# The squares of 24 norms move from VectorE to ScalarE in a planned transformer kernel

## The diff under test

In the pieces `oproj`, `ocproj` and `down` ScalarE squares `X` into `SQR` with its square function, once VectorE's addition has ended; VectorE no longer squares there. The two squares ahead of the first layer stay on VectorE. In the planner's lists the three pieces get a shorter stage on VectorE and a new last stage of 0.62 on ScalarE, and the orders of all engines are planned anew with these lengths. The priorities are the same.

```diff
@@ in steps(b)
-                  (("oproj", b), [("pe", 0.87), ("dve", 1.39)], [("heads", b, 1)]),
+                  (("oproj", b), [("pe", 0.87), ("dve", 0.74), ("act", 0.62)], [("heads", b, 1)]),
...
-          (("ocproj", b), [("pe", 0.87), ("dve", 1.32)], [("heads", b, 2)]),
+          (("ocproj", b), [("pe", 0.87), ("dve", 0.7), ("act", 0.62)], [("heads", b, 2)]),
...
-    c += [(("down", b), [("pe", 3.44), ("dve", 1.32)], [("ffn", b, i) for i in range(FC)])]
+    c += [(("down", b), [("pe", 3.44), ("dve", 0.7), ("act", 0.62)], [("ffn", b, i) for i in range(FC)])]
@@ ScalarE, do(piece, l)
+                elif s in ("oproj", "ocproj", "down"):
+                    act.wait_ge(W.free(piece, l), W.read(piece, l))
+                    nc.scalar.activation(SQR[b][:, :], X[b][:, :], ACT.Square).then_inc(sq_ready[b], 1)
                 elif s == "ffn":
@@ VectorE, do(piece, l)
                     ins.then_inc(W.free(piece, l), 1)
-                    dve.wait_ge(W.free(piece, l), W.read(piece, l))
-                    squares(b)
                 elif s == "ffn":
```

## The computation

```python
def rmsnorm(x, w):
    return x * jax.lax.rsqrt(jnp.mean(x * x, axis=-1, keepdims=True) + EPS) * w
...
for l in range(N_LAYERS):
    h = rmsnorm(x, n1[l])
    ...
    x = x + o                       # oproj
    h2 = rmsnorm(x, n2[l])
    ...
    x = x + oc                      # ocproj
    h3 = rmsnorm(x, n3[l])
    x = x + jax.nn.silu(h3 @ Wg[l].T) * (h3 @ Wu[l].T) @ Wd[l].T    # down
return rmsnorm(x, nf)
```

## Where the time went without the edit

| what | value |
|---|---|
| median of 3 runs | 867.44 us (866.53 to 872.85) |
| profiled execution, its span | 865.19 us, 863.4 us |
| TensorE busy | 739.5 us (86%) |
| VectorE busy | 524.6 us (61%) |
| ScalarE busy | 407.2 us (47%) |
| the layers, and the tail behind them | to about 730 us, then to the end |

### Its profile

How to read it: one execution, slowest core, us unless ns; L and a number is a source line. 1 busy time by engine, 2 the same in 40 slices (tenths; PEclk the granted TensorE clock), 3 DMA queues, 4 the chain that set the end, 5 groups by cost and what they waited for, 6 DMA issues and landing times.

```text
span 863.4 us, 14508 instructions
## 1 busy us (share of the span) xinstructions
PE 739.5 (86%) x6032; PEld 342.8 (40%) x6034; DVE 524.6 (61%) x858; ACT 407.2 (47%) x547; POOL 60.8 (7%) x107
## 2 busy tenths in 40 slices
PE   4677899897788998977889998878899989899997
PEld 1424453333344433333444343334443325354443
DVE  4799943556969435579674355997734564742412
ACT  2107586452364864434657644255774536342200
POOL 4101100010110000110100001110000000000000
PEclk9759999999999999999999999999999999999999
DMA  3513311211130121211301303021022000000000
GB/s 105 166 31 121 131 41 47 63 53 50 53 95 30 43 70 37 80 35 45 92 30 44 101 4 103 12 80 38 32 69 62 20 25 17 1 1 0 1 12 12
DMA packets 30974, 44.26 MB, mean 51 GB/s; under 512 B 7076, under 2 KB 22948, under 8 KB 30654
## 3 DMA queue, kind: packets, MB, share of 16 engines
q1 hardware_dynamic: 26558, 31.91, 12.4%
q0 software_dynamic: 4352, 11.44, 4.3%
HBM read 12.48 MB, written 0.52 MB: 15 GB/s over the span
## 4 chain that ended last, share of the span: by engine, by line
PE 55%; DVE 27%; ACT 7%; issue 4%; DMA 4%; SPq 3%; POOL 0%; another core or an unknown queue 0%; ACTq 0%; DVEq 0%; POOLq 0%
DVE mx L1526 16%; PE wide L1077 11%; PE wide L1183 6%; PE wide L842 4%; ACT prob L1255 4%; PE wide L858 4%; PE wide L922 3%; PE wide L1191 3%; PE wide L923 3%; PE wide L1045 2%; PE wide L930 2%; PE wide L1013 2%; PE wide L1096 2%; DMA qstack<-part 2%; SPq L709 2%
## 5 line engine op out<-in xcount | busy, mean ns | idle before, releaser
L1526 DVE TENSOR_REDUCE mx<-wide 128x2 f32<-128x768 f32 (+4 forms) x240 | 234.5, 1031 | 87.4 <-PE wide L955 44.2
L1255 ACT ACTIVATE prob<-wide 128x1024 f32<-128x1024 f32 (+1 forms) x224 | 216.0, 1023 | 93.4 <-PE wide L1027 59.9
L949 PE MATMUL wide<-kstack,qstack 64*128 64x512 bf16 (+3 forms) x512 | 69.9, 329 | 27.7 <-DVE mx L1526 12.3
L1077 PE MATMUL wide<-prob,va 128*32 128x512 f32 (+3 forms) x1024 | 75.5, 435 | 10.7 <-ACT prob L1255 4.8
L1013 PE MATMUL wide<-qstack,kstack 64*128 64x384 bf16 (+3 forms) x512 | 64.0, 315 | 20.8 <-DVE mx L1526 19.1
L858 PE MATMUL wide<-ident_bf 128*128 128x512 bf16 x284 | 70.7, 388 | 5.0 <-issue 5.0
L1259 ACT ACTIVATE oa<-wide 128x512 f32<-128x512 f32 x64 | 38.4, 600 | 60.5 <-PE wide L1077 60.5
L955 PE MATMUL wide<-tri_q,ident_halves 64*128 64x128 bf16 (+2 forms) x704 | 62.8, 261 | 0.0
L1219 ACT ACTIVATE ra<-wide,eps 128x512 f32<-128x512 f32 x34 | 23.3, 684 | 72.7 <-PE wide L842 52.5
L1027 PE MATMUL wide<-tri_k,ident_halves 64*128 64x256 bf16 (+1 forms) x640 | 57.4, 259 | 0.0
L1183 PE MATMUL wide<-qstack,wv_t 128*128 128x512 f32 x128 | 56.0, 593 | 0.1
(11 more groups left out here) (198 smaller groups left out, 1000.5 us busy)
## 6 DMA issues: line engine op xcount, KB each, us to landing
qstack<-part SPq DMA_DIRECT2D x96, 128.0 KB
kstack<-part POOLq DMA_DIRECT2D x48, 128.0 KB, 2.7
od<-oa SPq DMA_DIRECT2D x16, 256.0 KB, 2.4
on<-oa POOLq DMA_DIRECT2D x16, 256.0 KB, 2.7
w<-in_w SPq DMA_DIRECT2D x4, 832.0 KB, 4.9
wv_t<-in_wv SPq DMA_DIRECT2D x1, 2048.0 KB, 10.6
w<-in_w SPq DMA_DIRECT2D x4, 320.0 KB, 2.8
w<-in_w SPq DMA_DIRECT2D x4, 256.0 KB, 3.5
```

The costliest lines, as they stand in the source:

```text
L949: pe.matmul(slot[:, o:o + keys], QST[b][r, i0 + k, t * P:(t + 1) * P], KST[b][r, i0 + k, 0:keys], start=(k == 0), stop=False, skip_group_c ...
L1077: mm = pe.matmul(W.at(u, l)[32 * j:32 * j + 32, kt * P:L], operand, probs, start=(kt == 0), stop=(kt == NT - 1 or s == "cvalues"))
L1255: nc.scalar.activation(PR[0:rows, E.buffer(piece, l), :], W.at(piece, l)[0:rows, :], ACT.Exp, scale=SCALE).then_inc(W.free(piece, l), 1)
L1526: v.tensor_reduce(MX[b][:, p, t, :, i:i + n], banks.rearrange("p a (h k) -> p a h k", k=k), AX.X, ALU.max).then_inc(W.free(piece, l), 1)
```

## Expected

No engine alone was taken to set the end: TensorE carried 55% of the chain, VectorE 27%, ScalarE 7%. From 867.4 us, -4.6, +1.1 and +6 us gave 870 us, range 857 to 885 us.

## Timing with the edit

The kernel needs nearly the same time, 0.49% more.

| | before | after |
|---|---|---|
| median | 866.87 us (861.59 to 877.27, 20 runs) | 871.45 us (867.49 to 877.08, 20 runs) |
| ratio after / before | | 1.0049, 95% interval 1.0029 to 1.0069 |
| span of the profiled execution | 863.4 us | 870.6 us |
| VectorE busy | 524.6 us | 507.9 us |
| ScalarE busy | 407.2 us | 421.1 us |

The kernel became 0.5% slower, which is small but clear of the noise. The work moved as the diff says. The first two lines answer to those of the earlier trace rows, the groups to the earlier trace rows: the chain of the changed kernel by engine and by line, and then its groups (engine, out<-in, count, busy us, mean ns, idle before and its releaser).

What follows compares the result with a forecast made beforehand.

Steps and rivals of the forecast that it cites:

- The term for relief of VectorE: 24 squares removed from VectorE, 17.0 us, priced at VectorE's 27% share of the chain that ended last: -4.6 us.
- The term for ScalarE: 24 squares added on ScalarE, estimated at 15.1 us, priced at ScalarE's 7% share of the chain: +1.1 us.
- The term for squares caught behind exponentials: In ScalarE's in-order queue, squares and exponentials delay each other; six of 24 places, one exponential each: +6 us.
- The step on new orders: All engines' orders are planned anew, so old gaps close and new ones open; no size of its own.
- The way to slower that the prediction priced: Most squares meet exponentials on both batches' queues: 18 places, +18.4 us, about 882 us; slower by over 1% had chance 0.35.

## Afterwards

### Why the time came out as predicted, for other reasons

The forecast was no change within 1%, at 870 us; 871.45 us was measured against 866.87 us. The side was right and the size near, but the terms of the sum were not: that they met is luck.

**The main cause of the 0.5% is the newly planned order of the engines, with the filler matmuls that the plan puts into its gaps, and not the move of the squares.** With ScalarE making all 24 squares in the old orders, the kernel took 866.68 us, 0.9981 of the kernel before (0.9950 to 1.0012). With VectorE making them as before, in the new orders, it took 877.0 us, 1.0100 of it (1.0068 to 1.0131). With both changes, 871.45 us (1.0049). So the new orders cost 5 to 9 us whichever engine makes all the squares, and moving all 24 costs nothing that can be measured with the old orders and gains with the new. Both the layers' new orders and the tail's have a part in it (869.36 us, 1.0027, with the new orders in the layers alone; 868.72 us, 1.0024, in the tail alone). Order and fillers were not tried apart.

The cost of the orders isn't a fixed amount. With the new orders, 16 squares on ScalarE and only the 8 behind the self-attention sums back on VectorE, the kernel took 867.34 us (0.9977), no loss that can be measured. The traces show 2.6 us of that, the shorter queue of ScalarE told below; why the rest of the orders' cost is gone with it is open.

*The term for relief of VectorE was about twice too large.* The prediction multiplied 17.0 us of removed work by VectorE's 27% of the chain and expected 4.6 us. What came back in the traces is 0.73 us in one stretch of three of the four layers, from the cross-attention sum to the feed-forward sum of the second sequence, where VectorE is busy for 17.7 of 19.5 us (19.51 us fell to 18.78 us, both at a full clock): 2.2 us. The step that failed is the share. Taken over the whole kernel it prices a removed square as the average microsecond of VectorE, while at a full clock no other stretch shows a gain of that size.

*The term for ScalarE was three to four times too small.* The prediction took 7% of 15.1 us, 1.1 us. Between the self-attention sums of the two sequences the squares cost 0.64 to 0.70 us in each layer with the old orders (33.1 us became 33.76 us), and behind that another 0.23 us: about 3.6 us over four layers. With the new orders it is 0.69 and 0.07 us, about 3.0 us, since those orders lengthen the second stretch by 0.21 us whichever engine squares. ScalarE's exponentials empty the PSUM slots there, and TensorE waits for them: a queue that holds 7% of the chain over all held the pace in that stretch. Putting just those 8 squares back on VectorE took the changed kernel from 871.45 to 867.34 us, of which 2.6 us are seen in that stretch. Making each square twice added 0.51 us to that stretch in three of the four layers, and nothing where VectorE sets the pace.

*The term for squares caught behind exponentials happened at four places, and cheaply.* The prediction put six squares behind one exponential of 1.02 us each, for 6 us. The four squares behind the second sequence's self-attention sums do wait for an exponential of 1.02 us, 1.0 us each; but the stretch that holds this wait grew by only 0.23 us in each layer with the old orders, so some 1 us in all, which is part of the 3.6 us above. The number of places was near, and the step that failed is the price: it took the whole wait to reach the end. At the other 20 it is ScalarE that waits, for 54.3 us in all. Most of that seems to cost nothing, as ScalarE had waited for TensorE before (its idle time ahead of the exponentials fell from 93.4 to 80.1 us, that ahead of the norms' logarithm from 72.7 to 41.7 us).

*The step on new orders was named and not sized.* The prediction said that old gaps close and new ones open, and let the six exponentials stand for both. This is the term that decided: 4.8 us, the difference of 866.68 and 871.45 us, or 5.9 us by the ratios to the kernel before (0.9981 and 1.0049). What can be pointed at: in the last layer the wait for the second sequence's cross-attention sum takes 27.5 us in place of 26.84 us where the tail's new order is used, in five traces at a full clock; and the self-attention stretch is 0.1 us longer in each layer. Those account for 1.1 us. Behind the last sum TensorE runs ten filler matmuls where it ran three, as a large product no longer fills the wait for the router, but that stretch took 135.64 to 136.76 us with the old order and 136.40 to 137.15 us with the new, at different clocks, so its price is open. The rest lies in stretches in which the granted clock dips in some executions, and it isn't settled which of the swapped neighbours, or which fillers, are to blame.

*The way to slower that the prediction priced*, 18 squares behind exponentials and 882 us, was not met.

So the sum of -4.6, +1.1 and +6 us met the time because its errors cancelled. By the runs the sum is -2.2 us (VectorE's relief), +3.6 us (ScalarE's queue) and +4.8 to +5.9 us (orders): 6.2 to 7.3 us, against 4.2 to 4.6 us measured. The 1.6 to 3.1 us that are left over have the size of what a higher clock could give back (see the section on the hardware), but this isn't shown.

### What to carry to other kernels

A share of the critical path over the whole kernel is an average, and it prices a moved operation wrongly in both directions: cut the span at events that both kernels share, and ask in each stretch which engine's time comes through. Doubling the moved operation is a quick test of that, as it shows its price place by place. Where a change of lengths makes a scheduler plan anew, the plan is a change of its own, which can cost more than the change it was made for, and whose cost can depend on that change: time the new code in the old order and the old code in the new order before judging either.

### What the runs showed of the hardware

The granted clock of TensorE was mostly higher where ScalarE made the squares. The means over the timed runs were 0.961 for the kernel before (35 runs, 0.954 to 0.971; 0.962 in 23 others) and 0.959 for the new orders with VectorE's squares. With ScalarE's squares they were 0.965 in the old orders, 0.967 in the changed kernel, 0.967 with 8 squares back on VectorE, 0.967 with the new orders in the tail alone and 0.970 with each square made twice, but only 0.963 with the new orders in the layers alone. A straight line through the 35 runs of the kernel before gives some 6 us for each 0.01, so a clock higher by 0.004 (0.961 to 0.965) would go with about 2.6 us; this is an estimate, and the same line through the other kernels' runs gives 1 to 6 us. One place is seen. From the cross-attention sum to the feed-forward sum of the second sequence, the new orders with VectorE's squares had a clock of 0.91 to 0.92 in layers 0 to 2, of which layers 1 and 2 are

```profile
374.98:395.57 20.59, 17.18 (x94) 7.63 (x94) 17.68 (x26) 4.99 (x7) 3.13 (x6) 0.92 0.04 12
547.48:567.28 19.80, 16.98 (x94) 7.80 (x92) 17.72 (x26) 4.99 (x7) 3.16 (x6) 0.91 0.05 13
```

in the same columns as above, while the changed kernel stayed at 1.00 there, at 18.77 and 18.79 us. In layers 0 to 2 the clock dipped to 0.91 or 0.92 in this stretch in 4 of 6 cases in the two traces with all squares on VectorE, and in 2 of 18 in the six others, so a square on ScalarE does not rule it out. Between the two levels, 2.4 and 1.2 GHz, TensorE spent part of these stretches at the lower; it waits there for VectorE's maxima, 3.7 of 19.5 us idle with VectorE's squares (the longest wait 2.4 us) and 2.9 of 18.8 us with ScalarE's (1.6 us). That the shorter wait keeps the clock up is a reading of these rows and wasn't tried by itself. The Trainium skill, page "TensorE: Matmul & The Clock Gate", Part 1, says that, at a kernel's start, the same kernel shows a different number of matmuls at the low clock from run to run. No run here singles out the start; over whole executions one kernel's mean clock ranged from 0.954 to 0.971.

The square needed no table of its own: ScalarE loaded tables 26 times (12, 11, 2 and 1 by line) before and after, and a square took 628 ns beside 630 ns for an exponential of the same shape. The Trainium skill, page "ScalarE: Activation LUTs", section "Table sets: the hidden batching unit", says that cheap functions such as relu and copy are in every set as filler. The trace fits the square being one of these: it ran under the sets for the logarithm and for the sigmoid-weighted unit without a load.
